# Reading queries backwards instead of turning keys backwards in a decoder layer

## The edit

The token order of the keys is now forwards and that of the queries backwards. `lnTr`, its turns, its copies and the anti-identity are gone. The query projections read `lnT` with a descending stride, and the reversed order is undone in the attention loop: the weighted values go to PSUM rows in the reverse order of blocks, and ScalarE reads them with a descending stride. The third and fourth norm run as one chain over eight tiles, and GpSimd starts the one-hot table after all four norms. The load of the query weights comes after x. 36 more fill products follow the turn of the context. The copies of the cross values' weights go from VectorE to ScalarE. All eight cross-key products stand ahead of the third and fourth groups' turns, and the bias line behind them. The exponential slabs move from `lnT` to the region of `xn`, which is made larger.

```diff
+WARM_CONTEXT = 36
-        xn = sb("xn", [P, 2, 4, D])
+        xn_f = sb("xn_f", [P, 2 * (S + 2 * P)])
+        xn = xn_f[:, 0:8 * D].rearrange("p (a b c) -> p a b c", a=2, b=4)
-        eslab, _ = cut(lnT[:, :, :].rearrange("p a b -> p (a b)"), 0, [P, 2, ESLAB])
+        eslab, _ = cut(xn_f, 0, [P, 2, ESLAB])
...
+        def tokens(half, c, n):
+            if half:
+                return lnT[:, c, n * 512:(n + 1) * 512]
+            at = (n // 2) * S + 512 * (1 - n % 2)
+            return lnT[:, c, at:at + 512][:, ::-1]
...
-            sp.dma_start(wq_nat, xw_q.rearrange("(a p) n -> p a n", p=P)).then_inc(wq_in, 16)
             load_x(2)
             load_x(3)
+            sp.dma_start(wq_nat, xw_q.rearrange("(a p) n -> p a n", p=P)).then_inc(wq_in, 16)
...
-            pool.wait_ge(ln_done, 2)
+            pool.wait_ge(ln_done, 4)
             step(pool.memset(onehot, 1.0))
...
-                return act.activation(o_sb[:, o, :], ps[:, 6 + o, 0:D], ACT.Copy).then_inc(heads_out, 1)
+                return act.activation(o_sb[:, o, :], ps[:, 6 + o, 0:D][:, ::-1], ACT.Copy).then_inc(heads_out, 1)
...
             turn4("ctxT", 0, [(ctx_nat[:, 0:KC], ident, 0), (ctx_nat[:, KC:DC], ident, P)])
+            for _ in range(WARM_CONTEXT):
+                pe.matmul(ps[:, BANKS - 1, 0:2 * P], ident_b[:, 0:P], ident_b, start=True, stop=True, skip_group_check=True)
...
-            turn_half("lnT", "norm1", 0, ident, 0)
...
-            turn_half("lnTr", "norm1", 0, anti, 1, back=True)
+            turn_norm("lnT", "norm1", 0, ident)
             pe.wait_ge(wv_in, 16)
             cross_weights(wv_nat, "vT", 0)
             cross_weights(wv_nat, "vT", 1)
+            pe.wait_ge(const_ready, 4)
+            taken(pe, index["ceff", 0])
+            end(pe.matmul(job(pe, "bias", 0)[0:H, 0:RES], ceff, ramp, start=True, stop=True))
             turn_norm("lnT", "norm1", 1, ident)
-            turn_norm("lnTr", "norm1", 1, anti, back=True)
...
-            for n in range(4):
+            for n in range(8):
                 cross_keys(n)
+            turn_norm("lnT", "norm1", 2, ident)
+            turn_norm("lnT", "norm1", 3, ident)
...
-            turn_norm("lnT", "norm1", 2, ident)
-            turn_norm("lnTr", "norm1", 2, anti, back=True)
-            for n in range(4, 8):
-                cross_keys(n)
-            turn_norm("lnT", "norm1", 3, ident)
-            turn_norm("lnTr", "norm1", 3, anti, back=True)
...
-                src = lnTr if half else lnT
                 for c in range(CC):
                     last = pe.matmul(b_, wT[:, c, half * D + e * P:half * D + (e + 1) * P],
-                                     src[:, c, n * 512:(n + 1) * 512], start=(c == 0), stop=(c == CC - 1))
+                                     tokens(half, c, n), start=(c == 0), stop=(c == CC - 1))
...
-                    last = pe.matmul(ps[32 * c:32 * c + 32, 6 + o, 0:D], v_st[:, u, key_tile[g], :],
+                    last = pe.matmul(ps[P - 32 - 32 * c:P - 32 * c, 6 + o, 0:D], v_st[:, u, key_tile[g], :],
...
             first_norm(0)
+            first_norm(1)
...
+            first_norm(2, 2)
...
-            first_norm(1)
-            dve.wait_ge(const_ready, 5)
-            context_values(0)
-            context_values(1)
-            first_norm(2)
             dve.tensor_copy(line_sb, result(dve, "line", 0)).then_inc(dve_took, 1)
-            first_norm(3)
```

More of the change, by code:

```diff
@@ L103, in decoder_layer @@
         xt = sb("xt", [P, NT, D])
-        xn = sb("xn", [P, 2, 4, D])
+        xn_f = sb("xn_f", [P, 2 * (S + 2 * P)])
+        xn = xn_f[:, 0:8 * D].rearrange("p (a b c) -> p a b c", a=2, b=4)
         lnT = sb("lnT", [P, CC, TOK])
         o_all = sb("o_all", [P, NT, (H + 1) * DH])
-        lnTr = o_all[:, :, :].rearrange("p a b -> p (a b)")[:, 0:CC * TOK].rearrange("p (c t) -> p c t", c=CC)
         big = sb("big", [P, NT * H * 32])
@@ L119, in decoder_layer @@
         ident = sb("ident", [P, P])
-        anti = sb("anti", [P, P])
         ones = sb("ones", [P, P])
         bo_bc = sb("bo_bc", [P, D])
-        st = sb("st", [P, 4, 6])
-        mv = sb("mv", [P, 4, 2])
-        ln_s = sb("ln_s", [P, 4, 4])
+        st = sb("st", [P, 8, 6])
+        mv = sb("mv", [P, 8, 2])
+        ln_s = sb("ln_s", [P, 4, 8])
         rs = sb("rs", [P, 2, 4])
@@ L187, in decoder_layer @@
         sq, _ = cut(v_st_f, 0, [P, 4, 512], BF16)
-        resid, _ = cut(xn[:, :, :, :].rearrange("p a b c -> p (a b c)"), 0, [P, 4, 512])
+        resid, _ = cut(xn_f, 0, [P, 4, 512])
         slab = side[:, 0:2 * ASLAB].rearrange("p (a b) -> p a b", a=2)
@@ L217, in decoder_layer @@
         prefix, at = cut(ring_f, at, [P, S])
-        o_out, _ = cut(xn[:, :, :, :].rearrange("p a b c -> p (a b c)"), 0, [P, 4, 2 * D])
+        o_out, _ = cut(xn_f, 0, [P, 4, 2 * D])
         d_q = nc.dram_tensor("d_q", (3, H * DH, TOK), BF16, kind="Internal").ap()
@@ L239, in decoder_layer @@
         kmax_done, v_zeroed = sem("kmax_done"), sem("v_zeroed")
-        EXP_LINE = 7
+        EXP_LINE = 13
         stack_in = [sem(f"stack_in{u}") for u in range(UNITS)]
@@ L266, in decoder_layer @@
         jobs += [("wT", n, "act") for n in range(3)] + [("woT", 0, "act")]
[L267 to L274, removed]
+        jobs += turns("lnT", 0) + [("vT", 0, "act"), ("vT", 1, "act"), ("bias", 0, "dve")] + turns("lnT", 1)
+        jobs += [("wqT", n, "act") for n in range(4)] + [("biasT", 0, "dve")] + [("xa", n, "act") for n in range(8)]
+        jobs += turns("lnT", 2) + turns("lnT", 3) + [("line", 0, "dve")]
         jobs += [("xvw", n, "dve") for n in range(8)]
@@ L348, in after @@
             eng.wait_ge(job_done, index[name, key] + 1)
-        lnr_at = [(g // 2) * S + 512 * (1 - g % 2) for g in range(4)]
+        def tokens(half, c, n):
[3 more added lines that the diff above has]
+            return lnT[:, c, at:at + 512][:, ::-1]
         slot_of = [g % 3 for g in range(TILES)]
@@ L497, in _ @@
             pool.sem_inc(const_ready, 1)
-            step(pool.memset(anti[:, :], 0.0))
-            step(pool.affine_select(out=anti[:, :], in_=anti[:, :], compare_op=ALU.not_equal, fill=1.0,
-                                    base=1 - P, pattern=[[1, P]], channel_multiplier=1))
             pool.sem_inc(const_ready, 1)
@@ L663, in turned_group @@
                     copy(name, (g, c), lnT[:, c, g * 512:(g + 1) * 512])
[L665 to L669, removed]
             b_ = result(act, "ctxT", 0)
@@ L686, in _ @@
             copy("woT", 0, woT[:, :, :].rearrange("p a b -> p (a b)"))
-            both_ways(0)
-            both_ways(1)
+            turned_group("lnT", 0)
+            act.wait_ge(const_ready, 5)
+            for n in range(2):
+                b_ = result(act, "vT", n)
+                for hl in range(2):
+                    rows = slice(64 * hl, 64 * hl + 64)
+                    for b in range(B):
+                        ins = act.activation(vbd[rows, b * NK + 4 * n:b * NK + 4 * n + 4, 64 * hl:64 * hl + 64],
+                                             b_[rows, :].rearrange("p (k c) -> p k c", k=4)[:, :, b * KV:(b + 1) * KV],
+                                             ACT.Copy)
+                        ins.then_inc(act_took if hl and b else act_step, 1)
+            turned_group("lnT", 1)
             wqT_f = wqT.rearrange("p a b -> p (a b)")
@@ L693, in _ @@
             for n in range(8):
[L694 to L697, removed]
                 copy("xa", n, xa_f[:, n * 512:(n + 1) * 512])
-            both_ways(3)
+            turned_group("lnT", 2)
+            turned_group("lnT", 3)
+            taken(act, index["line", 0])
+            act.activation(eline_sb, line_sb, ACT.Exp).then_inc(act_step, 1)
             act.wait_ge(const_ready, 7)
@@ L764, in _ @@
                         act.wait_ge(g_pv, h * B + (b + 1))
-                        act.activation(o_sb[:, 0, :], ps[:, 6, 0:D], ACT.Copy).then_inc(g_heads, 1)
+                        act.activation(o_sb[:, 0, :], ps[:, 6, 0:D][:, ::-1], ACT.Copy).then_inc(g_heads, 1)
             for kind, k in plan:
@@ L799, in turn4, with turn_half, turn_norm @@
                 end(last)
-            def turn_half(name, kind, g, m, c, back=False):
+            def turn_half(name, kind, g, m, c):
                 i_ = ln_order.index((kind, g))
                 pe.wait_ge(ln_done, i_ + 1)
-                turn4(name, (g, c), [(xn[:, i_ % 2, i, c * P:(c + 1) * P], m, (3 - i if back else i) * P)
-                                     for i in range(4)])
-            def turn_norm(name, kind, g, m, back=False):
+                turn4(name, (g, c), [(xn[:, i_ % 2, i, c * P:(c + 1) * P], m, i * P) for i in range(4)])
+            def turn_norm(name, kind, g, m):
                 for c in range(CC):
-                    turn_half(name, kind, g, m, c, back)
+                    turn_half(name, kind, g, m, c)
             def cross_weights(w, name, n):
@@ L848, in _ @@
```

(46 more changed lines are left out.)

## The program it belongs to

```python
# x (2,1024,256), ctx (2,64,192)
x = x + attn(layernorm(x))          # 16 heads of 16, bias table[round(|i-j|/(S-1)*127)] @ Wpos per head
x = x + xattn(layernorm(x), ctx)    # 16 heads of 64, 64 context keys, out @ w_out + b_out
x = x + ffn(layernorm(x))           # 8 experts of 64; top-2 gate, top 512 of 1024 tokens per expert,
                                    # gelu(xg @ W1 + b1) @ W2 + b2, added back at the chosen tokens
# attn: softmax(q k^T / 4 + bias) v, then @ Wout^T
```

## Where the time went without the edit

| what | before |
|---|---|
| median of three runs | 629.9 us (629.19 to 630.83) |
| the profiled execution's own time | 630.85 us |
| its span | 629.1 us |
| TensorE (PE) busy | 571.7 us, 91% |
| VectorE (DVE) busy | 470.1 us, 75% |
| ScalarE (ACT) busy | 362.2 us, 58% |
| GpSimd (POOL) busy | 263.3 us, 42% |
| start of the projections (L910) | 56.10 us |

### Profiler output for the unedited kernel

The page is one execution under the profiler, slowest core; times in us unless marked ns, Lnnn a source line. Parts: engine busy times, 40 slices in busy tenths (PEclk is TensorE's granted clock), DMA queues, the critical chain, the costliest instruction groups (busy, mean ns, idle before and its releaser), DMA issues.

```text
span 629.1 us, 15229 instructions
## 1 busy us (share of the span) xinstructions
PE 571.7 (91%) x5534; PEld 327.6 (52%) x5534; DVE 470.1 (75%) x933; ACT 362.2 (58%) x470; POOL 263.3 (42%) x195
## 2 busy tenths in 40 slices
PE   6879999898999999999999969999989999667798
PEld 5766346343444444444444437557756777322386
DVE  3785642798999999999999945798797764567842
ACT  1552574898999999999999951233123332312100
POOL 3341672565666666666666654144235321000000
PEclk7999999899999999999999988999999999779899
DMA  9600564444444444444444002000000000000021
GB/s 239 211 18 1 201 205 137 145 145 142 140 142 141 141 141 141 140 140 141 140 141 139 24 4 71 1 0 1 1 1 1 2 0 1 1 0 1 0 68 67
DMA packets 30096, 53.07 MB, mean 84 GB/s; under 512 B 5900, under 2 KB 19004, under 8 KB 30060
## 3 DMA queue, kind: packets, MB, share of 16 engines
q1 hardware_dynamic: 28752, 52.36, 26.8%
q10 hardware_dynamic: 1308, 0.25, 0.3%
HBM read 43.88 MB, written 8.72 MB: 84 GB/s over the span
## 4 chain that ended last, share of the span: by engine, by line
PE 57%; DVE 19%; issue 10%; SPq 6%; DMA 3%; ACT 3%; DVEq 1%; POOL 1%; POOLq 0%; ACTq 0%
PE ps L935 12%; PE ps L953 9%; PE ps L1061 6%; PE ps L1049 6%; DVE ring L1237 5%; SPq L430 5%; PE ps L910 5%; PE ps L1088 5%; PE ps L798 4%; PE ps L1038 3%; DMA side<-d_line 2%; DVE ring L1402 2%; DVE xn L1147 2%; DMA big<-in_L_xattn_w_k_dram 1%; PE ps L962 1%
## 5 line engine op out<-in xcount | busy, mean ns | idle before, releaser
L1237 DVE TENSOR_TENSOR ring<-ps,side 128x1024 f32<-128x1024 f32 x192 | 224.5, 1217 | 33.2 <-PE ps L935 24.5
L748 ACT ACTIVATE ring<-ring 128x1024 f32<-128x1024 f32 x192 | 192.8, 1059 | 5.8 <-DVE ring L1237 4.1
L570 POOL TENSOR_TENSOR ring<-ring,lnT 128x1024 f32<-128x1024 f32 x64 | 153.4, 2398 | 97.6 <-ACT ring L743 86.9
L935 PE MATMUL ps<-side 97*32 97x512 bf16 x2048 | 139.1, 383 | 9.8 <-DVE ring L1237 6.6
L953 PE MATMUL ps<-ring,v_st 128*32 128x256 f32 x2048 | 134.5, 381 | 1.3 <-ACT ring L748 0.8
L953 PEld LDWEIGHTS ps<-ring,v_st 128*32 128x32 f32 x2048 | 60.5, 110 | 56.7 <-issue 10.4
L935 PEld LDWEIGHTS ps<-side 97*32 97x32 bf16 x2048 | 43.7, 96 | 82.5 <-DVE ring L1237 39.5
L743 ACT ACTIVATE ring<-ps 128x1024 f32<-128x1024 f32 x64 | 65.2, 1019 | 4.6 <-PE ps L935 4.6
L627 POOL TENSOR_TENSOR ring<-ring,x_s 128x1024 f32<-128x1024 f32 x16 | 30.4, 1902 | 80.5 <-DVE x_s L1301 80.5
L775 ACT ACTIVATE ring<-ring 128x1024 f32<-128x1024 f32 x16 | 16.9, 1058 | 80.3 <-DVE ring L1330 80.3
L1061 PE MATMUL ps<-xvw,ring 128*128 128x256 f32 x256 | 57.8, 380 | 0.6 <-ACT ring L659 0.6
(11 more groups left out here) (196 smaller groups left out, 678.4 us busy)
## 6 DMA issues: line engine op xcount, KB each, us to landing
side<-d_line SPq DMA_DIRECT2D x16, 832.0 KB, 11.5
lnT<-d_eline SPq DMA_DIRECT2D x16, 576.0 KB, 12.4
d_k<-side SPq DMA_DIRECT2D x8, 384.0 KB, 2.5
d_q<-ring SPq DMA_DIRECT2D x8, 384.0 KB, 2.5
side<-d_q SPq DMA_DIRECT2D x32, 96.0 KB
side<-d_k SPq DMA_DIRECT2D x32, 96.0 KB
xt<-in_x_dram SPq DMA_DIRECT2D x4, 512.0 KB, 12.9
side<-d_q SPq DMA_DIRECT2D x32, 64.0 KB
```

What stands on the lines that cost most here:

```text
L570: pool.tensor_tensor(r_, r_, eslab[:, u // 2, jt * P:jt * P + S], ALU.mult).then_inc(factor_done, 1)
L748: act.activation(r_, r_, ACT.Exp).then_inc(exp_done, 1)
L935: last = pe.matmul(ps[32 * c:32 * c + 32, 2 * slot_of[gi] + q, :], st_k[0:STACK, u, jt * P + 32 * c:jt * P + 32 * c + 32], st_q[0:STACK, u ...
L1237: dve.tensor_tensor(ring[:, g % TPB, :], ps[:, 2 * slot_of[g]:2 * slot_of[g] + 2, :].rearrange("p a b -> p (a b)"), slab[:, u // 2, at:at ...
```

## Expected

The prediction took the front, a chain of small TensorE jobs and serial VectorE norms, as setting the projections' start: 2 + 3.7 + 5.6 - 1 = 10.3 us earlier, from 56.10 to near 46, carried to the end: 619.6 us, range 614.5 to 625.

## Timing with the edit

The kernel now needs 1.1% less time.

The changed kernel takes 622.69 us (median of four runs, 621.71 to 625.08) against 630.2 us of the kernel before (median of four): ratio 0.9888, 95% interval 0.9853 to 0.9923. It is 7.5 us faster. The forecast was 619.6 us, with a range of 614.5 to 625, so the time lies inside. The gain is 1.1%, and its interval lies wholly on the faster side.

The account below looks back on a forecast made before the run.

Parts of the forecast that it names:

- the projections' start carries the gain to the end: From the projections on, work keeps its order, so the shift of their start (56.10 to near 46 us) lasts to the end.
- the 36 added fill products: Cross-key products at the beginning: fills keep TensorE at work ahead of them but overrun the key weights' landing; 2 us net gained.
- The reversed turns, 3.7 us: Front before the projections: the reversed turns disappear from TensorE, and as many copies from ScalarE; 3.7 us gained.
- The idle time of 5.6 us: TensorE between 26 and 46 us, waiting for the fourth norm beside GpSimd's one-hot work; merged, earlier norms gain all 5.6 us.
- 1 us kept back for the late one-hot table: Deducted from the front's gain: the table begins only after all four norms and the bias line precedes the cross values; 1 us.
- The way to the other side: Query projections: descending reads at half rate would double their 14.8 us, kernel about 634 us; chance of slower 0.06.

## Looking back

### Why the prediction was right in sign and too large in its gain

The main cause of the gain is that VectorE's fourth norm is no longer held up by GpSimd. In the kernel before, one of that norm's four last instructions took 3.68 us while GpSimd cleared the values' padding, 128x4096 elements in 3.62 us, and TensorE stood idle for 4.5 us behind it. With this clearing alone put behind the norm, in the kernel before, the four instructions took 1.40 us in place of 4.96, the projections started at 50.52 us in place of 56.10, and the kernel took 0.9951 (0.9923 to 0.9978) of its time. The whole change starts the projections at 49.15 us, 6.95 us earlier, and takes 0.9888 (0.9853 to 0.9923).

The Trainium skill has a rule for this ("SBUF — State Buffer", section "Who interferes with whom"): certain VectorE operations, tensor_scalar among them, can run in a mode that uses a port pair shared with GpSimd, and whichever comes second is blocked until the other's whole instruction is done. The trace agrees: the step grew from 1.38 to 4.95 us, by 3.57 us, about one clearing of 3.62 us. The runs show the hold-up and its end; that it is the port pair they do not show.

The change took the hold-up away in two ways at once. The merged norm ends at 34.6 us, earlier than the fourth norm did, and the clearing starts at 43.0 us, since in GpSimd's program it follows the one-hot table, which now waits for all four norms. The first would have been enough: in the changed kernel with the table begun after the second norm, as in the kernel before, the clearing started at 36.1 us, still 2.4 us behind the merged norm's end at 33.7.

What the reversal itself gives is smaller and not separated. Alone, in the kernel before, it did not bring the projections forward (56.38 us, with the first weights landing 1.8 us later) and took 1.0057 of the time. Added to the later clearing it left their start where it was (50.69 against 50.52 us), with a ratio of 0.9915 (0.9894 to 0.9937). With the 32 turns put back, the changed kernel starts its projections 2.65 us later and takes 0.9961 of the time before (0.9944 to 0.9979) in place of 0.9888, but much of that delay is a wait for a PSUM bank that their place in the order makes.

Point by point:

- That the projections' start carries the gain to the end: right within the spread. The loop behind it takes as long as before (VectorE's adds from 144 to 366 us before, 136 to 357.5 after).
- That the 36 added fill products would let the weight products of the cross keys leave the lower clock, 2 us net: the local effect was larger, the end of these products moved from 16.0 to 13.1 us, but it was not handed on. TensorE then waited 2.0 us for the load of the cross values' weights. In this execution the granted clock also fell to the lower level at 20 us, and the weight products of the cross values (the value products) ran at 0.43 us a pair. The wait alone does not decide that fall: with the one-hot table begun after the second norm TensorE waited 2.3 us at the same place and the clock stayed up. Even then the value products ended at 24.2 us, against 24.3 without the fills. In the changed kernel without the fills the projections started 0.8 us earlier, and the kernel took 0.9912 (0.9879 to 0.9946), overlapping 0.9888. At the front this term was worth about nothing; by the whole time it stays open.
- The reversed turns, 3.7 us (a figure that the rows named for it do not show; 20 turns took 2.34 us, which scales to 3.7 for 32): 2.65 us in the new order, though mostly by another way than priced, the bank that a turn needs rather than its own time. In the kernel before none of it came through to the start of the projections.
- The idle time of 5.6 us between 26 and 46 us, all put down to the fourth norm beside one-hot work: 4.5 us of it were that norm's and 1.1 us a wait of the cross-key products for ScalarE's copies. The place was right, the neighbour wrong. It was the clearing; the one-hot table was finished 8 us before, and had stretched the third norm by 1.0 us at most. That the reordering removed a hold-up of which the prediction had the cause wrong is in part luck.
- 1 us kept back for the late one-hot table: too little. The table ends the front now, and TensorE waits 2.07 us for it.

The prediction had the start of the projections near 46 us, and it came at 49.15. The fills (2 us counted, about nothing there) and the table (1 us counted, 2.07 measured) make up about 3.1 of these 3.15 us. With the table begun after the second norm the projections do start at 45.91 us, but in an execution in which the value products also kept the higher clock, so the agreement with 46 is in part luck; the kernel then takes 621.08 us, four runs from 618.62 to 623.89.

The way to the other side, a descending read at half rate, did not happen. The projections take 29.2 us in both kernels, and eight products take 3.63 us whether they read forwards or backwards.

What stays open: the reversal alone came out 0.57% slower than the kernel before over ten runs. The granted clock of these runs was lower, 0.957 in the median against 0.965 of the kernel before, and the profiled one has 0.85 against 0.93 between 366 and 412 us and a later landing of the first weights (11.02 us against 9.24). What lowered the clock no run shows. Together with the later clearing the reversal was not slower (0.9915 against 0.9951) and the granted clock was 0.976 in the median. What makes up the 1.4 us by which the changed kernel's projections start before those of the kernel with the later clearing alone is not taken apart either: the reversal, the merged norm and the new orders win more than that, and the late table takes 2.07 us back.

### What to carry to other kernels

When one engine's instruction takes several times as long as its twins, look at what the neighbour engine runs at that moment before shortening anything; here one wait that moved a clearing out of the way brought the projections 5.6 of the 7 us forward that a rewrite of the front did, though by the whole time only 0.49% of its 1.1%. Work that is removed from an engine counts only once that engine is what the stage waits for, so remove the last wait first and price the rest afterwards. What fills win at one stage is lost if the next stage waits for a load that they do not move.

### What the runs showed of the hardware

- TensorE's reads with a descending stride along the token axis (float32, 512 columns) took 602 ns on average for keys and queries together, against 599 and 605 ns with ascending reads. ScalarE's read of 128x256 from PSUM took 370 ns before and 370 ns after, when it was descending; over the other kernels the mean was 374 to 379 ns in descending reads and 378 ns in ascending ones.
- A VectorE tensor_scalar of 128x256 took 3.68 us beside a GpSimd memset of 3.62 us, and 0.41 us without one. Two of 128x4 took 0.49 and 0.89 us beside GpSimd's one-hot table, and 0.17 us without.
- TensorE's granted clock fell from 1.00 to 0.50 at 20 us in the changed kernel, after a wait of 2.0 us and some 1.6 us of work, and stayed at 1.00 in the changed kernel with the one-hot table begun after the second norm, after a wait of 2.3 us at the same place.
- Two executions whose loops agree within 0.6 us (adds from 144 to 366 us), one of the kernel before and one with the reversal alone, still differ by 4.5 us in span: the granted clock between 366 and 412 us was 0.93 in one and 0.85 in the other. Front gains of a few microseconds have to be read at the stage, and the runs of a single kernel here spread by up to 1.4%.
